# Zero products ahead of TensorE's waits, x's block maximum taken a turn earlier, and h's product in two halves, in a macaron transformer layer

## The diff under test

Zero products: `keep_busy` writes a 128x128 by 128x512 bf16 product of zeros into a PSUM bank that is free, n times. They stand ahead of the gate weights' transposes (13), ahead of `xT` in FFN1 for batches 2 (10), 11 and 12 (6), 13 to 15 (3), in FFN2 for batches 1 (14), 2 (8) and 3 (6), and ahead of `nm` for batches 0 (8) and 1 (5). TensorE's wait for the down weights' copies moves from `transpose_down` to the first `dn0`.

Order: in FFN1 ScalarE's squares (`lnV`) go ahead of the weights' magic numbers. With the weights, the weights' job goes first. Each job's waits now stand right ahead of its own maximum. In FFN2 from x batch 5 on, VectorE takes x's maximum in a step `xa` between `h0` and `hr`, one turn ahead of its `hq`; ScalarE's `lnN` goes ahead of its magic numbers. In FFN2 GpSimd makes h's product in two halves: the first in `hr`, the second in `hs`, a turn later, once the exponents of the next h are there (for the first two batches right behind the first).

```diff
-FFN_ORDER = "hT0 xT hT1 xq lnV gu0 lnS hq gu1 dn0 xr h0 hr h1 lnN dn1".split()
+FFN_ORDER = "hT0 xT hT1 lnV xq gu0 lnS hq gu1 dn0 xr h0 hr h1 lnN dn1".split()
+FFN2_ORDER = "hT0 xT hT1 xq gu0 lnN hq hs gu1 dn0 xr h0 xa hr h1 dn1".split()
+FFN2_LAG = {"xa": 0, "hs": FFN_LAG["hr"]}
+AMAX_AHEAD = 5
+WHOLE_BEFORE = 2
+WEIGHTS_BUSY = 13
+X_BUSY = ({2: 10, 11: 6, 12: 6, 13: 3, 14: 3, 15: 3}, {1: 14, 2: 8, 3: 6})
+NM_BUSY = {0: 8, 1: 5}
...
                     else:
-                        rescale(hquant, b + base, s)
+                        pool.wait_ge(hquant.step, QSTEPS * (b + base + 1))
+                        rescale_half(0, s, h_half_ready)
+                        if first(b, WHOLE_BEFORE):
+                            rescale_half(1, s, hquant.ready)
+                def h_rescale_rest(b, s, it):
+                    if halved(base, b) or first(b, WHOLE_BEFORE):
+                        return
+                    if not (isinstance(b, int) and b >= NB - 2):
+                        pool.wait_ge(hquant.step, QSTEPS * (b + base + 1) + QEXPS)
+                    rescale_half(1, s, hquant.ready)
...
-                quantise(x_job, (wquant, 0, 0, w_raw[:, 0:wn_gu], None))
+                quantise((wquant, 0, 0, w_raw[:, 0:wn_gu], None, ()), x_job)
...
-                        quantise(x_job(b + ahead, (s + ahead) % FFN_UNROLL), h_job(b, s))
+                        quantise(x_job(b + ahead, (s + ahead) % FFN_UNROLL), h_job(b, s),
+                                 x_with_amax=xquant if base and not first(b, AMAX_AHEAD - ahead) else None)
...
+            def keep_busy(bank, times):
+                for _ in range(times):
+                    nc.tensor.matmul(bank[:, :], zeros_bf[:, 0, :], zeros_bf[:, :, :].rearrange("p h k -> p (h k)"), start=True, stop=True)
+            pe.wait_ge(wquant.step, NORMED)
+            keep_busy(ot0, WEIGHTS_BUSY)
             pe.wait_ge(wquant.ready, 1)
...
-                    pe.wait_ge(xquant.ready, n + 1)
                     if base or not first(b, 1):
                         pe.wait_ge(f_xT_read, n)
+                    if isinstance(b, int):
+                        keep_busy(ps.xT, X_BUSY[n // NB].get(b, 0))
+                    pe.wait_ge(xquant.ready, n + 1)
```

More of the change, by code:

```diff
@@ L857, in blocks @@
                     return src.rearrange("p (n k) -> p n k", k=BLOCK)
[L859 to L862, removed]
+                for q, s, n, src, released, ready in jobs:
+                    if q is not x_with_amax:
+                        for source in ready:
+                            dve.wait_ge(*source)
+                        nc.vector.tensor_reduce(q.amax[:, :], blocks(q, src), AX_X, ALU.max, apply_absolute_value=True).then_inc(q.step, 1)
+                for q, s, n, src, released, ready in jobs:
+                    if q is x_with_amax:
+                        dve.wait_ge(x_amax_ready, n - NB - AMAX_AHEAD + 1)
+                    else:
+                        wait(q, n, 1)
                     if released:
                         dve.wait_ge(*released)
[L865 to L866 removed]
+                    nc.vector.tensor_scalar(q.scale[:, s, :], q.amax[:, :], 1.0 / 6.0, SCALE_MIN, ALU.mult,
+                                            ALU.max).then_inc(q.step, 2 if q is x_with_amax else 1)
+                for q, s, n, src, released, ready in jobs:
                     wait(q, n, 2)
                     nc.vector.reciprocal(q.inv[:, :], q.scale[:, s, :]).then_inc(q.step, 1)
[L869 removed]
+                for q, s, n, src, released, ready in jobs:
                     wait(q, n, 3)
@@ L963, in x_job @@
                 def x_job(b, s):
-                    dve.wait_ge(fln.out_ready, NT * (b + base + 1))
                     return (xquant, s, b + base, fln.out[:, s, :],
-                            (xquant.ready, b + base - 1) if base or not first(b, 2) else None)
+                            (xquant.ready, b + base - 1) if base or not first(b, 2) else None, ((fln.out_ready, NT * (b + base + 1)),))
                 def h_job(b, s):
-                    for j in range(NT):
-                        dve.wait_ge(h_ready[j], b + base + 1)
                     return (hquant, s, b + base, f_h[:, :, :].rearrange("p j i -> p (j i)"),
-                            (hquant.ready, b + base - 1) if base or not first(b, 2) else None)
+                            (hquant.ready, b + base - 1) if base or not first(b, 2) else None,
+                            [(ready, b + base + 1) for ready in h_ready])
                 ahead = ALONE
@@ L1022, in x_copy, with x_amax @@
                         nc.vector.tensor_copy(f_xT[:, s, :], ps.xT[:, 0:T]).then_inc(f_xT_read, 1)
+                def x_amax(b, s, it):
+                    if first(b, AMAX_AHEAD):
+                        return
+                    dve.wait_ge(fln.out_ready, NT * (b + base + 1))
+                    nc.vector.tensor_reduce(xquant.amax[:, :], fln.out[:, s, :].rearrange("p (n k) -> p n k", k=BLOCK), AX_X, ALU.max,
+                                            apply_absolute_value=True).then_inc(x_amax_ready, 1)
                 steps = {"xq": quantise_x, "xr": round_x, "hq": quantise_both, "hr": round_both, "xT": x_copy}
                 steps.update({f"h{j}": gate_up(j) for j in range(NT)})
+                if base:
+                    steps["xa"] = x_amax
                 return ffn_pipeline(base, steps)
@@ L1131, in transpose_down @@
                 last.then_inc(wT_filled, 1)
-                pe.wait_ge(wT_read, 4)
             def ffn(base, ps):
@@ L1169, in f @@
                             pe.wait_ge(last_ready, j + 1)
+                        elif base and j == 0:
+                            pe.wait_ge(h_half_ready, b + 1)
                         else:
@@ L1200, in f @@
                         if j == 0:
+                            if not base and first(b, 1):
+                                pe.wait_ge(wT_read, 4)
                             if base or not first(b, 1):
```

44 lines of the change are left out of this document (25 added, 19 removed).

## The program it belongs to

```python
x = x + 0.5 * ffn(layernorm(x), w_gate, w_up, w_down)
x = x + attn(layernorm(x), Wq, Wk, Wv, Wo, bo)      # 16 heads of 8, causal
x = x + 0.5 * ffn(layernorm(x), w_gate, w_up, w_down)

def fp4_quant_dequant(x):             # along the last dim, blocks of 16
    scale = max(max(abs(x_block)) / 6.0, 1e-12)
    idx = searchsorted(_MID, abs(x_block / scale))
    return _GRID[idx] * sign(x_block) * scale
def ffn(x, wg, wu, wd):               # every operand of every product quantised
    h = silu(fp4(x) @ fp4(wg).T) * (fp4(x) @ fp4(wu).T)    # 352 wide
    return fp4(h) @ fp4(wd).T
```

## Where the time went without the edit

| | us |
|---|---|
| median of the runs | 486.52 |
| runs | 491.36, 481.95, 486.52 |
| the profiled execution | 480.36 |
| its span | 478.6 |
| FFN1, startup and loop | 0 to 93.9 |
| FFN1 handed over to attention | 93.9 to 144.4 |
| attention | 144.4 to 362.8 |
| FFN2 | 362.8 to 478.6 |

### Its profile

The page is one execution under the profiler, slowest core; times in us unless marked ns, Lnnn a source line. Parts: engine busy times, 40 slices in busy tenths (PEclk is TensorE's granted clock), DMA queues, the critical chain, the costliest instruction groups (busy, mean ns, idle before and its releaser), DMA issues.

```text
span 478.6 us, 12396 instructions
## 1 busy us (share of the span) xinstructions
PE 390.8 (82%) x3433; PEld 285.9 (60%) x3433; DVE 417.0 (87%) x1132; ACT 317.4 (66%) x861; POOL 259.1 (54%) x479
## 2 busy tenths in 40 slices
PE   0558888887886899998999999988895778888886
PEld 0325665665574567676767767666553556656665
DVE  3788999998888879998999998878868999999994
ACT  3557888777651767777778777776773456656643
POOL 6455666645525457776777776656671242233321
PEclk9988999998899789999999999999999889999999
DMA  7887000000445444445554445440000000000001
GB/s 215 239 132 134 4 0 0 1 1 17 131 144 146 141 125 127 127 123 148 149 149 131 130 135 147 137 140 21 7 1 1 2 12 23 22 22 22 22 12 44
DMA packets 38440, 39.30 MB, mean 82 GB/s; under 512 B 1789, under 2 KB 35453, under 8 KB 36093
## 3 DMA queue, kind: packets, MB, share of 16 engines
q1 hardware_dynamic: 38397, 38.79, 30.5%
HBM read 21.91 MB, written 10.49 MB: 68 GB/s over the span
## 4 chain that ended last, share of the span: by engine, by line
PE 42%; issue 23%; DVE 10%; ACT 10%; POOL 8%; DMA 5%; POOLq 0%; ACTq 0%; DVEq 0%; SPq 0%
PE bank L1299 7%; PE bank L1326 6%; PE bank L1268 5%; DMA q_stack<-nmT 4%; PE bank L1159 4%; PE bank L1160 3%; PE bank L1188 3%; POOL hq_out L551 3%; PE bank L1245 3%; PE bank L1330 3%; ACT probs L790 2%; PE bank L1356 2%; POOL fln_rstd L577 1%; PE bank L1146 1%; PE bank L1179 1%
## 5 line engine op out<-in xcount | busy, mean ns | idle before, releaser
L1050 DVE TENSOR_REDUCE nm<-bank 128x2 f32<-128x512 f32 (+1 forms) x192 | 126.6, 682 | 20.6 <-PE bank L1268 18.3
L790 ACT ACTIVATE probs<-bank 128x512 f32<-128x512 f32 x192 | 108.7, 608 | 38.2 <-PE bank L1299 37.2
L619 POOL TENSOR_SCALAR_AFFINE_SELECT probs<-probs 128x256 f32<-128x256 f32 (+1 forms) x192 | 90.3, 485 | 59.0 <-ACT probs L790 56.9
L1299 PE MATMUL bank<-q_stack,k_stack 75*128 75x256 bf16 (+1 forms) x512 | 74.1, 248 | 9.8 <-ACT probs L790 5.0
L1268 PE MATMUL bank<-k_stack,q_stack 127*128 127x256 bf16 (+1 forms) x512 | 74.3, 250 | 1.5 <-DVE nm L1050 1.5
L551 POOL TENSOR_TENSOR xq_out<-xq_grid,xq_scale 128x256 f32<-128x256 bf16 x32 | 24.4, 762 | 76.5 <-DVE xq_grid L894 76.5
L1159 PE MATMUL bank<-wguT,f_xT 128*128 128x352 f32 x128 | 57.5, 534 | 6.3 <-ACT f_xT L713 4.3
L1299 PEld LDWEIGHTS bank<-q_stack,k_stack 75*128 75x128 bf16 x512 | 37.3, 97 | 29.4 <-ACT probs L790 13.7
L1188 PE MATMUL bank<-wdT,f_hT 128*128 128x128 f32 (+1 forms) x384 | 53.4, 275 | 1.4 <-ACT f_hT L731 1.4
L720 ACT ACTIVATE f_silu<-bank 128x352 f32<-128x352 f32 x64 | 29.3, 458 | 37.1 <-PE bank L1160 37.0
L1188 PEld LDWEIGHTS bank<-wdT,f_hT 128*128 128x128 f32 (+1 forms) x384 | 49.9, 191 | 6.5 <-ACT x_all L705 0.9
(11 more groups left out here) (149 smaller groups left out, 876.4 us busy)
## 6 DMA issues: line engine op xcount, KB each, us to landing
q_stack<-q_parts SPq DMA_DIRECT2D x16, 576.0 KB
k_stack<-k_parts SPq DMA_DIRECT2D x16, 576.0 KB
q_parts<-qk_parts SPq DMA_DIRECT2D x16, 192.0 KB, 2.1
k_parts<-qk_parts SPq DMA_DIRECT2D x16, 192.0 KB, 2.4
v_stack<-zeros_bf SPq DMA_DIRECT2D x1, 2048.0 KB, 10.1
k_parts<-qk_parts SPq DMA_DIRECT2D x16, 128.0 KB, 2.3
out_dram<-x_all SPq DMA_DIRECT2D x15, 128.0 KB, 1.8
q_stack<-mask_q SPq DMA_DIRECT2D x1, 1664.0 KB
```

Of the source, the lines that this page charges most:

```text
L619: nc.gpsimd.affine_select(out=v, in_=v, compare_op=ALU.is_ge, fill=0.0, base=0, pattern=[[0, heads], [1, P]], channel_multiplier=-1).then_ ...
L790: nc.scalar.activation(probs[:, c, :], ps[:, :], ACT.Exp, scale=SCALE).then_inc(done, 1)
L1050: nc.vector.tensor_reduce(nm[:, j, h0:h0 + n], ps[:, :].rearrange("p (h k) -> p h k", h=n), AX_X, ALU.max, negate=True).then_inc(done, 1)
L1299: last = nc.tensor.matmul(ps[:, w * n:w * n + w], k_stack[0:SROWS, s, HG * g + h, k0:k0 + P], q_stack[0:SROWS, s, HG * g + h, q0:T], start ...
```

## A guess before measuring

VectorE was taken to bound FFN2 and FFN1's loop, TensorE at half clock the startup and low stretches. Terms summed to -11.6 us, 480.36 to 468.8 profiled; with 6.16 us to the median, 475.0, range 467 to 485.

## Timing with the edit

New time over old: 0.986, so faster.

The changed kernel takes 477.22 us, the median of 20 runs (474.19 to 482.29); the kernel before took 484.69 in the runs beside them (20 runs, 481.74 to 491.36). The ratio is 0.986, with a 95% interval of 0.984 to 0.988: 1.4% faster, less than the 2% that the prediction set as the bound of its "faster". The ratio is formed from the runs within 1.5% of each kernel's fastest, so it is not quite the quotient of the two medians (0.985). The forecast was 475.0 in a range of 467 to 485.

What follows compares the result with a forecast made beforehand.

Steps and rivals of the forecast that it cites:

- startup: Startup up to batch 0's silu: earlier weights' maximum, and gate pairs at full clock behind 13 zeros; -4.2 us.
- batch 2: Batch 2 in FFN1: ten zeros ahead of xT remove the low stretch's loss; -1.0 us.
- handover: FFN1 batches 12 to 15: six or three zeros fill waits and lift two low stretches; -1.5 us.
- attention's start: Attention's first turns: eight and five zeros in the waits before nm keep the clock up; -3.0 us.
- attention itself: The rest of attention: nothing is changed there, so 0 us.
- FFN2's first turns: FFN2's start: fourteen zeros delay h's sum by 2.4 us, some comes back; a loss of +1.3 us.
- FFN2 loop: FFN2 h batches 3 to 13: moved x maximum and half products save 0.25 us a turn; -2.7 us.
- Rival (b): Zero products do not hold the clock and their queue costs: +3.1 us, 489.6 us; chance 0.08.
- Rival (a): Something else bounds handover and attention's start, so full clock gives nothing there: 4.5 us lost, 479.5 us; chance 0.2.
- rival (c): In FFN2 the fourteen zeros cost nothing and the second half product misses the sum: 471.1 us; chance 0.17.
- low stretches that only move: Sign named as showing the forecast wrong: in the profile after, half-clock stretches turn up elsewhere; no size given.
- Rival (d): The clock falls all the same in other places, so low stretches' gains go by half: 478.5 us; chance 0.13.

Runs made afterwards that it cites:

- e_again: The changed kernel, unedited, run and profiled a second time: 478.48 us, ratio 0.9895 to the kernel before.
- e_no_zeros: The changed kernel with all zero products left out, orders, early maximum and half products kept: 482.84 us, ratio 0.9953 to the kernel before.
- e_no_fourteen: The changed kernel without the fourteen zeros ahead of batch 1's xT in FFN2: 476.16 us, ratio 0.9854 to the kernel before.
- e_combined: The changed kernel with FFN2's norm ahead of the silu, no fourteen zeros, and nine zeros ahead of batch 3's xT in FFN1: 472.59 us, ratio 0.9783.
- e_zeros_alone: The kernel before with only the zero products and TensorE's moved wait for the down weights added: 485.52 us, ratio 1.0037.
- e_norm_early: The changed kernel with ScalarE writing the normed x ahead of the silu in FFN2: 477.51 us, ratio 0.9857 to the kernel before.
- e_no_xa: The changed kernel with x's maximum back at the head of hq in FFN2: 476.64 us, ratio 0.9893 to the kernel before.
- e_light_stacks: The changed kernel loading only 24 of 72 stack rows from batch 4 on, so later batches compute on old parts: 468.43 us, ratio 0.9676.
- e_best: e_combined with ScalarE issuing the row maxima's DMA and four zeros ahead of attention's last nm: 471.11 us, ratio 0.9709 to the kernel before.

## Looking back

### Why the prediction was right and wrong

The total was near, 477.2 against 475.0, and most terms held; but the sum for the profiled execution was not near (-11.6 forecast, -3.8 measured), and it is partly luck that the median was: the two largest misses went opposite ways. By step of the sum, in the profiles:

| step | forecast | measured | from |
|---|---|---|---|
| startup | -4.2 | -4.0 | silu of batch 0; 3.5 at h's maximum in e_again |
| batch 2 | -1.0 | -0.4 | 4.01 to 4.38; 1.07 gained at batch 2, 0.85 given back at batch 3 |
| FFN1 loop | -0.5 | -0.5 | 4.38 to 4.84 |
| handover | -1.5 | -2.3 | 4.84 to 7.14 |
| attention's start | -3.0 | -3.2 | 7.14 to 10.37 |
| attention itself | 0 | +6.3 | 10.37 to 4.07; +3.1 in e_again |
| FFN2's first turns | +1.3 | +1.3 | 4.07 to 2.82 |
| FFN2 loop | -2.7 | -1.2 | 2.82 to 4.03 |
| last turns | 0 | +0.3 | 4.03 to 3.7 |

**Right.** The low stretches were TensorE's own bound and zero products lift them: no zeros, no gain there (e_no_zeros). Rival (b) fell at once: within the first thirteen zeros (10.56 to 15.65) the distance of their starts falls from 0.43 to 0.22 us, and the weights' transposes behind them take 0.83 us for six where they took 1.41 without zeros. Rival (a) fell with 3.2 us at attention's start. The fourteen zeros cost what I said in VectorE's chain (idle 1.04 us at the reciprocal, 2.25 us of lead from the first to the second h maximum, 2.4 forecast) for the reason I gave. What I did not see is that the clock falls behind them more often when they are gone, so that leaving them out gives back 1.2 and not 2.25 in e_no_fourteen's profile. With the 1.04 us the first half of rival (c) fell. The page "TensorE: Matmul & The Clock Gate" of the Trainium skill, Part 1, ties the gate to how busy TensorE is; products of zeros counted as busy here, by the 0.22 us between them at the startup and by the granted clock of 1.00 in the row at 148.12.

**Batch 2: the step "-1.0" failed.** The low stretch moved on: "low stretches that only move" was what I had named as wrong. TensorE waits 2.83 us before batch 3's xT, since FFN1's chain is as long as ever and batch 3 has no zeros. Nine zeros there keep the 0.85 (in e_combined's profile; its runs also contain two other edits). Rival (d) had this place and the end of attention, but not half of all.

**Startup: right as a sum, wrong as a composition.** I added 1.2 us a pair to what the orders free. e_zeros_alone and e_no_zeros show that these are not separate gains (0.3 and 1.9 alone, 4.2 together at batch 1): a full clock in batch 0 is worth something only if x of batch 1 comes early enough to keep it.

**FFN2 loop: mis-sized, with the wrong limit.** I gave lnN "its 0.96 us of idle time ahead of the magic numbers". That idle time belonged to a turn in which VectorE was late. When VectorE gets faster (e_norm_early shows it by taking the norm out), ScalarE's chain (gates, silu 0.44, norm 0.79, magic 0.30 and 0.77) ends last, and the norm is in it. And the collision that I priced at 0.15 to 0.2 us is 0.05, as the maximum stands between the half product and the sum: it holds for e_no_xa (0.34), not for this kernel. So the second half of rival (c) nearly held, and still the loop did not give its 4.2, since ScalarE set the turn. With the norm moved, the turn is 6.34: 0.32 us under before, against my 0.25.

**Attention itself: "nothing is changed; 0" was the largest miss in the profile, and at least half of it is no effect of the change** (6.3 and 3.1 us in two executions of one kernel). Its length differs by execution with how the row maxima's DMA meets the stack loads, and with whether the clock falls behind the last nm. The kernel before's profile (182.3 us) is the shortest of the eleven that do the whole computation with the row maxima on SyncE's queue; e_light_stacks shows the cause. Whether a faster start makes the meeting worse on average is open: one profile of before does not say. An estimate from the medians: outside this stretch the changed kernel gains 10.0 us in the first profile (10.37 less 0.37) and 7.5 in e_again (8.57 less 1.12), and the medians lie 7.5 apart, which leaves 0 to 2.5 us for it.

**The step from profile to median failed the other way.** I carried the 6.16 us between the profiled execution and the median of three runs. Over 20 runs it is 4.3 before and 0.6 after. Time and mean clock of runs of before, from the 23 beside e_no_zeros, in order of time (first, twelfth, last), and of the 20 of the changed kernel (first, tenth, last):

| run | before | after |
|---|---|---|
| shortest | 480.39 us at 0.968 | 474.19 us at 0.996 |
| middle | 485.63 us at 0.965 | 477.20 us at 0.996 |
| longest | 492.99 us at 0.950 | 482.29 us at 0.975 |

Those 3.7 us (4.3 less 0.6) are gained in the median over what the pair of profiles shows. Part of them is chance of the one profile of before, whose attention was short. The clock explains little more: the profiled execution of before had 0.968 where the median of the 23 is 0.965, worth at most some 1.4 us (an estimate: 0.003 less over 480 us is 2.9 us more at half clock, and at most half of that is lost). The higher clock of the changed kernel's runs comes with the zeros: e_no_zeros has 0.953 to 0.975, e_zeros_alone 0.975 to 0.993. That e_zeros_alone is no faster all the same shows how little a mean clock says of the time. How the 3.7 us divide is open. The two misses, +6.3 and -3.7, cancel in part, and that is luck: it is why 475.0 came near 477.2.

### What to carry to other kernels

A wait of TensorE that ends in a low stretch has a price behind it, not in it; fill it with products of zeros only where the queue would be idle anyway, count them by the shortest idle time there, and then look one batch further on. An engine's idle time is room for a moved instruction only as long as the engine it waits for stays as late: follow the ring round once at the new pace. And compare several executions stage by stage before a loss in an unchanged stage is put down to the change.

### What the runs showed of the hardware that I had not expected

- Two executions of one kernel with the same busy times of TensorE in 2-us stretches (1.87, 2.00, 1.97, then 1.04 and 1.05) and the same wait of 0.96 us ahead of attention's last nm had the clock at 1.00 and at 0.50 behind it, and so it is over the kernels: low in five profiles of twelve, at a cost of 0.8 to 3.6 us. A gap that is harmless in one profile is not thereby harmless.
- A 24 KB DMA a turn cost TensorE 4.4 to 14.9 us in attention beside 1.15 MB of loads a turn on its queue, and nothing beside a third of them. With it issued from ScalarE's queue TensorE still waited 4.4 us (4.3 in e_best), against 6.5. The Trainium skill, page "DMA: Bandwidth & Descriptors", section "Queues, rings and completion order", says that each DMA engine takes turns between the queues it has work for; a wait that shrinks but stays agrees with this.
- A DMA issue on ScalarE, with the wait for its own copy, holds its stream for 1.23 us (0.87 to 1.51 in twelve turns), though the issue itself is shown as 0.73.
